# A hand-kept order of 4,063 steps for a four-layer attention kernel: its first 750 and last 1,750 steps in another order

### Which function is being tuned?

```python
# layer 0 ("self", then "cross")
x = ln1(x + attention(x, x, x, mask_self))
x = ln2(x + attention(ctx, ctx, x, mask_cross))
x = ln3(x + relu(x @ W1.T + b1) @ W2.T + b2)
# layer 1 ("l1")
qn, cn = layer_norm(x), layer_norm(ctx)
x = qn + attention(qn, cn) @ wo + bo
# layer 2 ("l2"): one key head, each query sees a band of 129 keys, gated, RMS norm, less the mean over tokens
a = banded_attention(x, ctx) @ Wo + bo
g = silu(concat(a, x) @ Wg + bg)
x = rms(a * g + x * (1 - g)); x = x - mean(x, over tokens)
# layer 3 ("l3")
x = x + attention(layer_norm(x), layer_norm(ctx)) @ wo + bo
x = x + gelu(layer_norm(x) @ w1 + b1) @ w2 + b2
```

### What does the change do?

Four tables, the list of primes and the order change; no function does. Of the tables the lines that differ are these:

```diff
 ADDED = {
     ("self", "max"): (
-        "00000000 00000000 01100000 00111000 11000000 11111011 10000000 00001000 "
-        "11111001 00100000 10100000 10110000 00001001 11100100 01100000 00100100"),
+        "00000000 10100000 01100000 10011000 10010000 11111011 10000000 00001000 "
+        "10111001 00100000 10100000 10110000 10000111 11100001 11100000 00100101"),
     ("cross", "max"): (
-        "00000000 01010111 00000010 01101010 00001000 00000000 01011011 00000000 "
-        "00000000 01110111 10100000 01111001 00000011 00101000 00000010 00000000"),
+        "00000000 01011111 00000010 01101010 00001000 00000000 01011011 00000000 "
+        "00000000 11111111 10000000 01111101 00000110 00101000 00000000 00000000"),
...
 CAPPED = (
-    "00000101 00000000 10000001 10000001 10100000 00100000 10100000 10100000 "
-    "01111001 11100001 10100000 00100000 00111001 11100000 00000000 10101001"
+    "00001001 00000000 10001001 10000001 10100000 00101000 10100000 10100000 "
+    "01111001 10100001 00100000 00001000 00111001 11100000 00000000 00001000"
 )
...
 PRIMES = (
-    "self.pre0 self.pre2 self.pre1 self.pre3 self.pre4 self.pre6 self.pre5 self.pre7 cross.pre0 cross.pre2 "
+    "self.pre0 self.pre1 self.pre3 self.pre4 self.pre6 self.pre5 self.pre7 cross.pre0 cross.pre2 cross.pre1 "
...
 ORDER = (
-    "s00sAAARsAA00000Q00QQS0QAAAAsB01AA0QA0BBQ0As0BQ0A0000101100Q101R0B1B01BA0001R0s0A00ss011AR11001A0S0R"
+    "sAR0AsA000sA0000AQ00BQAASQA1QsA00QBA00AAs100AQ01Q10RB0B1A1RS001B100As00s11B0A00000SB1A0011R00001R21R"
...
```

More of the change, by code:

```diff
@@ L145 @@
 PRIMES = (
-    "self.pre0 self.pre2 self.pre1 self.pre3 self.pre4 self.pre6 self.pre5 self.pre7 cross.pre0 cross.pre2 "
-    "cross.pre1 cross.pre3 cross.pre4 cross.pre5 cross.pre7 cross.pre6 l2.pre0 l2.pre1 l2.pre2 l2.pre3 l2.pre4 "
-    "l2.pre5 l2.pre7 l2.pre6 l2.prx0 l2.prx1 "
+    "self.pre0 self.pre1 self.pre3 self.pre4 self.pre6 self.pre5 self.pre7 cross.pre0 cross.pre2 cross.pre1 "
+    "cross.pre3 cross.pre4 cross.pre5 cross.pre7 cross.pre6 l2.pre0 l2.pre1 l2.pre2 l2.pre3 l2.pre4 l2.pre5 "
+    "l2.pre7 l2.pre6 l2.prx0 l2.prx2 l2.prx1 "
 )
@@ new lines @@
+    "101BB0B2Q0210T020S2s01022S1012AS21s20211C0RA0D22212RR02202R1101R120s01CA210011102R00R20R1222A0A111C0"
+    "2C12Cs001C1100111121101011C1CC0s1C01121010212001012012000C12C020121B2100001CC202001002122B2100B10122"
+    "B0CS0220B22201121221011121221CC22212121VS222111212S002CQ011112010E11Q2R2001Q2R001110121010210S210021"
+    "2011S12011S2000202011R00201210S00RC22Q000s11RR20100RA2211R01R1SA0212012011T121BA2E1A0112101102Q0221R"
+    "11021QA222020T2212B020022221T221Q00D200R0D1222012000SQ2001S20T02B02010202002011002B202S20SSS200212S2"
@@ new lines @@
+    "10022S10212B22012222122002122201122201211021101UQ201213D333Q123D3D3333S21Q112D011T311331223111E1T3C2"
+    "311SCCCD312C3U1U133322223313331D233033312D312232132D31D2S2V331D1D33213224ED3422434E244243D4421224F22"
+    "DEE42D24U344E4DEE2EU224U444F34T43F22E4T422343E4U1E42ET4F4E24424433E4234F4T44EF3234T4323T2334344T3333"
+    "24TF243F4EU544F42U4F3344UF3U3434F5333434453534V33354554434353355D3VV435553335U53V4D53U45V55U34444445"
+    "U34D453443455F453D45G2DF53F34555F35445334555434535334333455354FFF354535353445335E54V3453V5533334335V"
@@ new lines @@
+    "V45355E54E4E33V5E5F44535554555335544555443545434V5435444F5545435445334T334535TF454544453454T43T3VG45"
+    "4F4H3T354T3T543T333F45344345554U34543W33D4UT3U3U5343443G4534U4D4VD53433D445D54435E4443TE444544545454"
+    "G4544455554T53444U355455E33445E5453355EX4445553553554544534344453433444543443544W334X4U434344H334433"
+    "4534V3434433534345334535353V343V43334353345W5534VV343545UU3VVG5G343VH5U5GU3535753V6V64V566566565G565"
+    "G5565556556G5655G5G667767FW75776WG5WH5676H776F563657FHW6677FXFX5575H7H6H6675H66H4X6H6HHX57737X67G566"
@@ new lines @@
+    "H6765665577H6777G7765775H775755Y77577776H55755XHX5757X5H76675577G77556X5575XI55556777577G57IXX5577G7"
+    "75G766777565665W777W7767IW5676HX7H756W6H5WW6W56577H7866I86756I868766688867667Y67867686688YW666877686"
+    "7YYY7767I686I867657687Y76678687678778687J876876887688868788G67G8G77G867678G88687766I78X8I77I7I87X6I7"
+    "66776I7I766768867I7Y677686I7I6686I6788686Y867I68667YH6688888YZJ76YY86768886688777886887868887H88Y887"
+    "76X888XWX778J67Y8W76HXI876788686HH76866I8778887W87Z77688W767XXI7768777I78W68766776W787786I8Z6768868h"
@@ new lines @@
+    "7768X668676666W6X87666866JX8K687768878667g88ZW688gWg78788G68G78W8688778G86767787768876886G767G877876"
+    "76W76877676677K7667776776668687786g6h8676788766Y7686Y667686Y8YZ67668Y8766g7Y6886YY867Y8g76867688J86a"
+    "6J6988J87999888899998899I888888IIY9I9I898899886Z889Z98JJ998989J8JJh8899J98Ja9K9Ya9Jgh9K98ha68989888a"
+    "998a8889a89J9aa9889K8aLK888988K9aa8a89988888aa8K9haJJaa89JaLa9Z9aK89Zaa7998KaZaK8aaa8K9K89KZ988889b9"
+    "aLbb9ZaL89bba9a99baa9ab9bKbZhaaK9b9La9ZKJZa9bb999K9bKbabJ99ab9999bgMaJb9L9aLbLJ9ba9b9ab9J8ba99baabg9"
@@ L210 @@
+    "effeeefffefeefffeeffeffefPfPffPffffefeffeffedlePffeflefffffeflelefflflffeflflfffeflllffPffffffffffff"
+    "effffffffffffffffffffffffffffffffffffffffffffffffffffffff"
 )
```

79 lines of the change are left out of this document (26 added, 53 removed).

### What does the profiler show before the change?

The page is one execution under the profiler, slowest core; times in us unless marked ns, Lnnn a source line. Parts: engine busy times, 40 slices in busy tenths (PEclk is TensorE's granted clock), DMA queues, the critical chain, the costliest instruction groups (busy, mean ns, idle before and its releaser), DMA issues.

```text
span 2342.3 us, 50407 instructions
## 1 busy us (share of the span) xinstructions
PE 2227.5 (95%) x18071; PEld 1699.2 (73%) x18071; DVE 1675.2 (72%) x4061; ACT 1267.8 (54%) x2647; POOL 523.5 (22%) x1120
## 2 busy tenths in 40 slices
PE   7899999999999999999999999999999999999967
PEld 4677777777786777877767777877777677777644
DVE  6678687777768778586776878687767777687442
ACT  3454556575565547546464655456474654645522
POOL 4222122231112222121212322122231211222100
PEclk9899999999999999999999999999999999999987
DMA  7412122231222133212122431222233121122110
GB/s 227 125 51 64 48 77 68 79 97 50 75 57 62 41 92 87 66 48 79 38 61 58 113 88 43 55 65 66 66 84 82 53 69 42 52 62 56 30 29 12
DMA packets 164246, 159.19 MB, mean 68 GB/s; under 512 B 17824, under 2 KB 162720, under 8 KB 162976
## 3 DMA queue, kind: packets, MB, share of 16 engines
q1 hardware_dynamic: 164000, 155.97, 24.4%
HBM read 35.71 MB, written 4.19 MB: 17 GB/s over the span
## 4 chain that ended last, share of the span: by engine, by line
PE 63%; issue 19%; DVE 6%; POOL 4%; POOLq 2%; DMA 2%; ACT 2%; DVEq 1%; SPq 1%; ACTq 0%
PE bank L1321 14%; PE bank L1311 11%; PE bank L1409 8%; PE bank L1351 8%; PE bank L1384 7%; PE bank L1376 3%; PE bank L1302 3%; DVE neg_max L1189 2%; PE bank L1528 2%; PE bank L1347 2%; SPq L706 1%; POOL rstd L802 1%; POOL resid L812 1%; PE bank L1558 1%; PE bank L1379 1%
## 5 line engine op out<-in xcount | busy, mean ns | idle before, releaser
L958 ACT ACTIVATE probs<-bank 128x512 f32<-128x512 f32 (+1 forms) x1280 | 644.6, 584 | 238.8 <-PE bank L1384 193.9
L1189 DVE TENSOR_REDUCE neg_max<-bank 128x2 f32<-128x512 f32 (+1 forms) x1054 | 634.0, 658 | 107.8 <-PE bank L1351 102.3
L1321 PE MATMUL bank<-par,hidden_t 128*128 128x256 f32 x1792 | 419.5, 384 | 5.6 <-ACT hidden_t L893 2.9
L1321 PEld LDWEIGHTS bank<-par,hidden_t 128*128 128x128 f32 x1792 | 335.1, 192 | 59.5 <-ACT hidden_t L893 6.2
L1384 PE MATMUL bank<-query_stack,key_stack 99*128 99x256 bf16 x2048 | 345.1, 275 | 6.9 <-DMA query_stack<-max_rows 4.8
L1351 PE MATMUL bank<-key_stack,query_stack 96*128 96x256 bf16 x2048 | 318.1, 279 | 20.7 <-issue 11.3
L1311 PE MATMUL bank<-tok_t,par 128*128 128x256 f32 x1408 | 333.5, 386 | 4.5 <-ACT tok_t L893 3.1
L1311 PEld LDWEIGHTS bank<-tok_t,par 128*128 128x128 f32 x1408 | 261.6, 193 | 42.4 <-ACT tok_t L893 6.2
L1351 PEld LDWEIGHTS bank<-key_stack,query_stack 96*128 96x128 bf16 x2048 | 196.9, 99 | 103.7 <-issue 35.9
L1409 PE MATMUL bank<-probs,values 128*17 128x256 f32 x4096 | 259.6, 385 | 1.0 <-ACT probs L958 0.6
L1384 PEld LDWEIGHTS bank<-query_stack,key_stack 99*128 99x128 bf16 x2048 | 194.4, 98 | 64.6 <-DMA query_stack<-max_rows 12.0
(11 more groups left out here) (172 smaller groups left out, 3405.4 us busy)
## 6 DMA issues: line engine op xcount, KB each, us to landing
query_stack<-query_pieces SPq DMA_DIRECT2D x480, 128.0 KB, 2.4
key_stack<-key_pieces SPq DMA_DIRECT2D x384, 128.0 KB, 2.4
tok_t<-in_x_features SPq DMA_DIRECT2D x16, 256.0 KB, 2.7
m_in<-in_mask_self SPq DMA_DIRECT2D x16, 256.0 KB, 3.5
x_in<-in_x SPq DMA_DIRECT2D x16, 256.0 KB, 3.0
c_in<-in_ctx SPq DMA_DIRECT2D x16, 256.0 KB, 3.1
ctx_t<-in_ctx_features SPq DMA_DIRECT2D x16, 256.0 KB, 2.9
m_in<-in_mask_cross SPq DMA_DIRECT2D x16, 256.0 KB, 3.2
```

The lines of the kernel that those rows point to most:

```text
L958: a_.activation(probs[:, n % PROB_BUFS, k, :, 0:width(l)], bank[:, :, 0:width(l)], ACT.Exp, scale=SCALE[l]).then_inc(exped, 1)
L1189: v.tensor_reduce(neg_max[:, n % HALVES, t, 2 * (u % 4):2 * (u % 4) + 2], bank[:, :, 0:width(l)], AX.X, ALU.max, negate=True).then_inc(max ...
L1321: last = pe.matmul(bank[:, t, :], src[:, t * P:(t + 1) * P], weight, start=(t == 0 and n == 0), stop=(n == len(parts) - 1), skip_group_che ...
```

### How long did it take before?

| | us |
|---|---|
| median of 3 runs | 2344.01 (2342.96 to 2345.2) |
| the profiled execution's own time | 2344.41 |
| its span | 2342.3 |
| TensorE busy | 2227.5 (95%), mean granted clock 0.98 |
| VectorE busy | 1675.2 (72%) |
| ScalarE busy | 1267.8 (54%) |
| GpSimd busy | 523.5 (22%) |
| transfers | 159.19 MB, 68 GB/s over the span |

### What was expected?

TensorE, busy 95% of the span, was taken to bound the kernel, with its holes and half-clock work. The terms summed to -11.9 us from 2344.41, so 2332.5, and 2332 with the median's 0.4 less; range 2323 to 2342.

### Faster or slower?

The edit saved 0.6% of the run time.

| | before | after |
|---|---|---|
| median, same chip (6 runs each) | 2343.49 | 2327.5 (2322.38 to 2333.31) |
| ratio | | 0.994, 95% interval 0.9915 to 0.9965 |
| span of the profiled execution | 2342.3 | 2328.6 |

What follows compares the result with a forecast made beforehand.

Steps and rivals of the forecast that it cites:

- A: Start of batch 0: q no longer waits for the folded weights' copy, query pieces come forward; -1.5 us, ends -3.6 and +1.0.
- B: Batch 1's first scores: wait at 46.5 goes with groups 6 and 2 behind the query copies; -4.7 us, ends 0 and -4.7.
- C: Half-clock stretch behind the wait before batch 1's first scores: clock comes back; -2.0 us, ends 0 and -2.8.
- D: columns_l3 and row_l3: weigh0 of batch 1 no longer stands between, so the hole grows; +1.9 us, ends 0 and +4.
- E: Batch 2's mask, wait at 111.9: group 4 earlier, mask before the copies; -2.1 us wait, -1.0 clock, ends 0 and -3.8.
- F: Masks: ten fewer units of self and cross masked by TensorE before the maxima; -3.5 us, ends 0 and -4.4.
- G: Batch 15 alone, from 2240 us: exp0 and exp2 of l2 primed and lose their caps; -0.5 us, ends 0 and -1.5.
- H: New waits from reordering: head +1.5 us (0 to +6), last 1750 steps 0 (ends -6 and +6).
- rival 2: Last part gains too, a third of its holes closes and a clock fall goes: 8 us more, 2324; chance 0.14.
- rival 1: Batch 1's last query copy was late for its own sake, not for the group ahead; wait stays, 2339; chance 0.18.

Runs made afterwards that it cites:

- e_start: Changed kernel with parameter group 0 issued behind batch 0's query copies, and wo_self and layer 2's key copies behind 0.self.max3; 2324.22 us, 0.9916 of the kernel before.
- e_par0_early: Changed kernel with parameter group 0 issued some 5 us sooner, in front of all key copies; 2325.26 us, 0.9924 of the kernel before.
- e_fill: Changed kernel with exp2 and weigh0 of batch 1's self attention moved ahead of row_l3; 2323.92 us, 0.9921 of the kernel before.
- e_par64: `e_par6` with parameter group 4 also moved behind the load of batch 2's mask; 2336.13 us, 0.9969 of the kernel before.
- e_tail: Kernel before in its first part, with the changed kernel's order and mask tables from batch 6 on; 2338.45 us, 0.998 of the kernel before.
- e_par6: Kernel before with parameter group 6 issued three steps later, behind batch 1's last query copy; 2335.19 us, 0.9969 of the kernel before.
- e_par6_back: Changed kernel with parameter group 6 put back directly in front of batch 1's last query copy; 2335.67 us, 0.9973 of the kernel before.

### Why was the prediction right?

The total was 4.5 us too high, within the range and on the right side; the terms were not all right, and that their errors cancel as far as they do is luck.

**A failed.** The step was "that could bring the query pieces 3.6 us forward" with the bytes as the only brake. The pieces did come: the last query copy was issued at 15.55 where it had been 18.04. But the first scores came at 22.60, 1.98 us later than in the earlier trace rows; -1.5 was forecast, even the end of +1.0 was passed. It is not one execution's luck: they come at 19.8 to 21.4 in the six traces with the old beginning and at 22.0 to 23.6 in the five with the new. The term costed what has to land and gave the move of `par0` no cost of its own. Issued at 10.93 and not at 5.53, group 0 took 7.7 us to land, directly ahead of the query copies, which took 6.2 to 7.0 us each; and from 8 to 12 us the DMA engines moved 252 GB/s where they had moved 397. `e_start` and `e_par0_early` take this away in two ways, and the scores come sooner in both. Their times, 2324.2 and 2325.3, are 2 to 3 us below the changed kernel's, which was not run beside them.

**B and C held.** -6.7 forecast; one moved letter gave -6.9 in the medians, and -7.3 at 1.self.turn0. In the changed kernel the shift goes from +2.9 to -6.7 between batch 0's last turn and batch 1's first, 9.6 us, more than the term. But 0.self.turn1 also comes 0.1 to 4.2 us late in the four other traces with the old beginning and the old tables there, so part of the 9.6 is where the profiled kernel before happened to stand.

**D held**, 4.06 - 2.23 = +1.83 for +1.9 (the old order's wait was 2.2 to 3.6 us over its executions); `e_fill` shows that the hole could be filled, and with it more than the hole came back.

**E: about right in size, by the wrong wait.** -3.1 forecast, and the shift goes from -3.8 to -7.8 between 0.cross.turn0 and 2.self.turn0. The term's step was that the mask, late behind group 4, holds TensorE until 114.25. The chain of the earlier trace rows ends at 113.57; what ended the wait was batch 2's last query copy, landed at 114.16 behind the same group. `e_par64` freed the mask alone and the wait stayed. It takes a group that is out of the way of the query copies, which the change does by issuing it a turn earlier. The term named that move, but not for this reason.

**F held in its conversion** (0.82 measured, 0.80 used); the gain of the ten units alone was not measured. Six of the ten units, net, are in batches 10 to 15, 6 x 2 x 0.22 = 2.6 us at full price and some 2.2 by that conversion. That layer 2's units cancel holds for the whole list only: between (8, l2, turn1) and (15, l2, turn1) its exponentials have six more mask matmuls, 6 x 0.165 = 1.0 us back.

**G did not come.** Batch 15's chain waits as before:

```profile
2228.34 0.52 PE L1412 MATMUL bank<-probs,values_l 128*17 128x192 f32 x8 [1.34 <-ACT probs L958]
```

against 1.29. TensorE waited for the exponentials, primed or not.

**H failed for the last part.** It was taken as 0 with ends of 6 to both sides, and rival 2 (8 us more) had 0.14. Measured in the one pair of profiles: -8.4, of which the holes give (997.8 - 968.76) - (989.4 - 962.67) = 2.3 and the busy time 6.1. Some 2 of that is what F had for this part. In this pair most of the rest is clock, as rival 2 had it. The stage at the fall in the changed kernel:

```profile
1820.00:1830.00 10.00, 7.68 (x60) 4.86 (x59) 6.23 (x13) 6.15 (x13) 3.03 (x6) 0.83 0.44 117
```

against 20 us at 0.83 in the earlier trace rows: the fall is there but half as long. Over the 180 us from 1820 (before) and from 1808 (after) the busy time below full clock costs 6.3 and 2.7 us, busy by one less the granted clock, summed over nine stages. Over the thirteen executions compared above the clock counts for less. Between (8, l2, turn1) and (15, l2, turn1) the five with the old last part have on average 28.3 us of holes and 967.2 of busy time, the eight with the new one 27.1 and 963.1; the clock below full costs 4.8 us (1.7 to 6.8) and 3.8 us (3.4 to 5.1). So the 5.2 us are 1.2 of holes, 0.9 of clock and 3.1 of other busy time, of which the masks explain 2.6 - 1.0 = 1.6. The other 3 of the pair's 8.4 belong to the execution that was profiled. `e_tail` alone shows the last part's share in its time (0.998). Beyond the 2 us that F had in the sum, the last part won some 3 us that H did not have, a third of what rival 2 had; with 3 us to either side of the 5.2 this excess is hardly told from nothing. Which of the moved steps does it was not tried.

So the total, -16 by the medians for a forecast of -12, is a miss of 3.5 us in A (-1.5 forecast, +2.0 measured), made up for by what follows batch 0 (9.6 where B and C had 6.7) and by E (4.0 for 3.1), and some 3 us from the last part that were not in the sum. This is read from one pair of profiles, whose steps scatter by as much as these terms; the rest, 1 to 2 us, is inside the spread of the medians. One sum of the working was wrong: the bounds of A to E were put at -17 and -2, and the ends of the five terms add up to -14.9 and +5.0. The range did not go by them.

**The page that was weighed.** Two kernels with the group moved one way and the other (`e_par6`, `e_par6_back`) and fourteen landings of the same copies (at most 3.9 us without the group ahead, 7.1 to 11.8 with it) show a copy that comes down late when 1408 KB were issued just before it on the same queue. The Trainium skill, "DMA: Bandwidth & Descriptors", section "Queues, rings and completion order", says that completion is not first in, first out per issuing engine. No run here shows a later transfer done before an earlier one. Where the events tell a landing for certain, because no later transfer of the same semaphore had been issued (some 330 in each trace), the later one never came first, in any of the fourteen traces; a landing that is told by counting the events of several transfers cannot decide it. What fell is the reading that rival 1 made of the page, that a small transfer behind a large one is not held up.

### What carries over to other kernels?

Where one queue issues all transfers, look first for a large load just ahead of a small copy that someone waits for: here the copy took 7.1 to 11.8 us behind 1408 KB and 2.3 to 3.9 without, and one moved step was worth 6.9 of the 16 us. When a step is moved, go through every queue that it is on and ask what stands behind it there: term A was right about the step it looked at and wrong about the load that came to stand ahead of the copies. When several things end near one wait, take the time at which each was done: term E named the mask, and the copy beside it came 0.6 us later. And an early wait in an in-order list is often just a place where ready work (here two steps) can go first.

### What did the runs show that was not expected?

The last stretch, from (15, l3, turn0) to the end, is the same code in all these kernels with nothing beside it, and took 46.4 to 46.5 us in six of the fourteen profiled executions and 48.9 to 49.4 in the other eight. The granted clock of the stretch was 0.86 in each of the six and 0.76 to 0.80 in the eight. Two stretches of feed-forward work in the changed kernel, then the same two in `e_start`:

```profile
2297.75 3.78 PE L1321 MATMUL bank<-par,hidden_t 128*128 128x256 f32 x8 [0.68 <-ACT hidden_t L893]
...
2307.03 10.03 PE L1311 MATMUL bank<-tok_t,par 128*128 128x256 f32 x32 [0.68 <-ACT tok_t L893]
```

```profile
2292.92 2.00 PE L1321 MATMUL bank<-par,hidden_t 128*128 128x256 f32 x8 [0.67 <-ACT hidden_t L893]
...
2300.41 9.37 PE L1311 MATMUL bank<-tok_t,par 128*128 128x256 f32 x32 [0.67 <-ACT tok_t L893]
```

The same eight matmuls take 3.78 us or 2.00, behind the same waits, and the whole stretch with a granted clock of 0.76 or 0.86. The stretch before it, batch 15 from (15, l2, turn1), was 51.8 us in one execution of the changed kernel and 48.8 in another. So a few us at the end of this kernel come and go from one execution to the next, and a single profile should be compared stage by stage and not by its span.
